# Routing and token scatters in the edge loop, edges and experts in one block

## What was changed

- `Routing` does what the last block did at its start, for one batch of tiles at a time: two tiles per round in rounds 4 to 12 of the edge loop, then four, then the last three. Expert counts are carried from batch to batch. Each batch's tokens are scattered as soon as its places are known.
- Normalised rows go straight to `rows_all`, and `Wo` reads the turned sums in place, so the ScalarE copies `keep` and `agg_copy` go. In the last round and behind it, the pairs' remaining steps are ordered anew.
- The edge phase, its skipped second version and the experts share one block. The weights of experts 0 and 1 are loaded in the last quads, into the space of the edge rows.
- The eight experts are written out. `W1` and ReLU take 391 columns, the last chunk of an expert 7 rows. The transposes of the next expert stand between the second and third chunk of `W2`, whose products wait for one ReLU each.

```diff
+    def sums_of(self, c, k, n):
+        return self.agg[:, k, n, :] if self.copies else self.v["agg_turned"][:, k, (2 * c + n) * P:(2 * c + n + 1) * P]
+    def normed(self, c):
+        return self.hn if self.copies else self.v["rows_all"][:, 2 * c:2 * c + 2, :]
...
+class Routing:
...
+    BATCHES = [(2 * n, 2 * n + 2) for n in range(NR - 4)] + [(2 * NR - 8, 2 * NR - 4), (2 * NR - 4, REAL_TILES)]
...
+    def highest(self, d, n):
+        lo, hi = self.BATCHES[n]
+        w, own = hi - lo, Own(d, self.own, self.links(n))
+        logits = self.v["logits"][:, lo:hi, :]
+        ready(d, self.put_ready, n)
+        own.link(d.tensor_reduce(self.best[:, 0:w], logits, AX.X, ALU.max))
+        d.tensor_tensor(self.shown[:, 0:w, :], logits, self.widen(self.best, w), ALU.subtract).then_inc(self.shifted, 1)
+    def choose(self, d, n):
+        lo, hi = self.BATCHES[n]
+        w, own = hi - lo, Own(d, self.own, self.links(n) + 1)
+        shown, probs, hot = self.shown[:, 0:w, :], self.probs[:, 0:w, :], self.hot[:, 0:w, :]
+        best, sums, pick, number = self.best[:, 0:w], self.sums[:, 0:w], self.pick[:, 0:w], self.number[:, 0:w, :]
+        d.wait_ge(self.exped, n + 1)
+        own.link(d.tensor_reduce(sums, probs, AX.X, ALU.add))
+        own.link(d.reciprocal(sums, sums))
+        own.link(d.tensor_tensor(probs, probs, self.widen(self.sums, w), ALU.mult))
+        own.link(d.tensor_reduce(best, probs, AX.X, ALU.max))
+        own.link(d.tensor_tensor(shown, probs, self.widen(self.best, w), ALU.is_lt))
+        own.link(d.scalar_tensor_tensor(out=shown, in0=shown, scalar=float(EXPERTS), in1=number, op0=ALU.mult, op1=ALU.add))
+        own.link(d.tensor_reduce(pick, shown, AX.X, ALU.min))
+        own.link(d.tensor_tensor(hot, number, self.widen(self.pick, w), ALU.is_equal))
+        for j in range(w - 1):
+            own.link(d.tensor_tensor(self.carry[:, j + 1, :], self.carry[:, j, :], self.hot[:, j, :], ALU.add))
+        d.sem_inc(self.hot_ready, 1)
+        own.link(d.tensor_copy(self.v["send_all"][:, lo:hi, D:D + 1], best.unsqueeze(2)))
+        own.link(d.tensor_scalar(pick, pick, float(CPAD), -1.0, ALU.mult, ALU.add))
+        own.link(d.tensor_tensor(self.carry[:, w, :], self.carry[:, w - 1, :], self.hot[:, w - 1, :], ALU.add))
...
+    def settle(self, d, n, bank=None):
+        lo, hi = self.BATCHES[n]
+        w, own = hi - lo, Own(d, self.own, self.links(n + 1) - 5)
+        place, pos, off, pick = self.place[:, 0:w, :], self.pos[:, 0:w], self.off[:, 0:w], self.pick[:, 0:w]
+        d.wait_ge(self.place_done, n + 1)
+        own.link(d.tensor_copy(self.carry[:, 0, :], self.carry[:, w, :]))
+        own.link(d.tensor_tensor(place, self.hot[:, 0:w, :], self.counts(bank, w).rearrange("p (t e) -> p t e", e=EXPERTS), ALU.mult))
+        own.link(d.tensor_reduce(pos, place, AX.X, ALU.add))
+        own.link(d.tensor_scalar(off, pos, float(CAP), float(FAR), ALU.is_gt, ALU.mult))
+        own.link(d.tensor_tensor(off, off, pick, ALU.add))
+        d.tensor_tensor(self.put[:, lo:hi], off, pos, ALU.add).then_inc(self.put_ready, 1)
+    def exponents(self, a, n):
+        lo, hi = self.BATCHES[n]
+        w = hi - lo
+        a.wait_ge(self.shifted, n + 1)
+        a.activation(self.probs[:, 0:w, :].rearrange("p t e -> p (t e)"), self.shown[:, 0:w, :].rearrange("p t e -> p (t e)"), ACT.Exp)\
+         .then_inc(self.exped, 1)
+    def places(self, t, n, bank=None):
+        lo, hi = self.BATCHES[n]
+        w = hi - lo
+        t.wait_ge(self.hot_ready, n + 1)
+        ready(t, self.put_ready, n)
+        out = self.counts(bank, w)
+        self.nc.tensor.matmul(out, self.v["upto"][:, :], self.hot[:, 0:w, :].rearrange("p t e -> p (t e)"), start=True, stop=False)
+        self.nc.tensor.matmul(out, self.v["ones"][:, :], self.carry[:, 0:w, :].rearrange("p t e -> p (t e)"), start=False, stop=True)\
+            .then_inc(self.place_done, 1)
+    def scatter(self, g, n):
+        lo, hi = self.BATCHES[n]
+        g.wait_ge(self.put_ready, n + 1)
+        for tile in range(lo, hi):
+            g.indirect_dma_start(self.v["slots"], bass.IndirectOffsetOnAxis(ap=self.put[:, tile:tile + 1], axis=0),
+                                 self.v["send_all"][:, tile, :], None,
+                                 bounds_check=EXPERTS * CPAD - 1, oob_is_err=False).then_inc(self.moved, 16)
...
+                for e in range(2):
+                    sp.wait_ge(sum_done, QUADS_ALL - 3 + 2 * e)
+                    experts.load_first(sp, e)
+                    sp.wait_ge(sum_done, QUADS_ALL - 2 + 2 * e)
+                    experts.load_second(sp, e)
+                    experts.load_biases(sp, e)
...
+                if k == 7 and r >= 4:
+                    route.scatter(g, r - 4)
...
+                for n in range(NR - 4, len(route.BATCHES)):
+                    route.scatter(g, n)
...
+                if k == 3 and r >= 4:
+                    route.places(t, r - 4)
...
+                    if r >= 4:
+                        route.exponents(a, r - 4)
...
-                if at == (5, False) and routed:
-                    pairs.keep(a, r - 3)
...
+                a.activation(route.warm[:, :], pairs.eps[:, :], ACT.Exp)
...
+                if at == (2, False) and r >= 4:
+                    route.choose(d, r - 4)
...
+                    if r + 1 < NR:
+                        d.wait_ge(pairs.logit_done, r - 2)
+                        route.highest(d, r - 3)
+                if k == 3 and r >= 4:
+                    route.settle(d, r - 4)
...
+            sp.wait_ge(route.moved, 16 * REAL_TILES)
+            tokens(0)
+            tokens(1)
+            for e in range(2, EXPERTS):
+                sp.wait_ge(x.y_done, CT * (e - 1))
+                x.load_first(sp, e)
+                x.load_second(sp, e)
+                sp.wait_ge(x.guarded, CT * (e - 1))
+                x.load_biases(sp, e)
+                tokens(e)
...
+                    n = LIVE[c]
+                    d.wait_ge(x.y_done, CT * e + c + 1)
+                    one = ans[0:n, h, c, :]
+                    d.tensor_tensor(one, banks[4 + c % 2][0:n, 0:D], x.b2[0:n, h, :], ALU.add).then_inc(x.ans_ready, 1)
...
+        @block.tensor
+        def _(t):
+            def turn(e):
+                t.wait_ge(x.load_in[e % 2], LOADS * (e // 2 + 1))
+                ready(t, x.c_copied, KB * e)
+                for k in range(KB):
+                    for c in range(CT):
+                        last = nc.tensor.transpose(banks[k][:, c * P:(c + 1) * P], rows[:, e % 2, c, k * P:(k + 1) * P], ident[:, :])
+                    last.then_inc(x.turned, 1)
+            turn(0)
+            for e in range(EXPERTS):
+                h = e % 2
+                t.wait_ge(x.c_copied, KB * (e + 1))
+                for f in range(FC):
+                    ready(t, x.m_ready, FC * e + f - 1)
                     for k in range(KB):
-                        a.wait_ge(turned, r * (2 * KB) + (KB * h + k + 1))
-                        a.activation(cols[:, k, :], banks[k][:, :], ACT.Copy).then_inc(c_copied, 1)
+                        last = nc.tensor.matmul(banks[2 + f % 2][:, 0:CAP], x.w1[h][:, k, f * P:(f + 1) * P], cols[:, h, k, 0:CAP],
+                                                start=(k == 0), stop=(k == KB - 1))
+                    last.then_inc(x.m_done, 1)
+                for c in range(CT):
+                    n = LIVE[c]
+                    ready(t, x.ans_ready, CT * e + c - 1)
                     for f in range(FC):
-                        a.wait_ge(m_done, r * (2 * FC) + (FC * h + f + 1))
-                        a.activation(mid[:, f, :], banks[2 + f % 2][:, :], ACT.Relu, bias=b1s[:, h, f:f + 1])\
-                         .then_inc(m_ready, 1)
-        @block.tensor
-        def _(t_):
-            t_.wait_ge(hot_ready, 1)
-            n = TILES * EXPERTS
-            nc.tensor.matmul(banks[0][:, 0:n], upto[:, :], hot[:, :, :].rearrange("p t e -> p (t e)"), start=True, stop=False)
-            nc.tensor.matmul(banks[0][:, 0:n], ones[:, :], running[:, :, :].rearrange("p t e -> p (t e)"), start=False, stop=True)\
-              .then_inc(place_done, 1)
-            t_.wait_ge(put_ready, 1)
-            with t_.Fori(0, EXPERTS // 2) as r:
-                for h in range(2):
-                    t_.wait_ge(load_in[h], r * 80 + 80)
-                    for k in range(KB):
-                        for c in range(CT):
-                            last = nc.tensor.transpose(banks[k][:, c * P:(c + 1) * P], rows[:, h, c, k * P:(k + 1) * P], ident[:, :])
-                        last.then_inc(turned, 1)
-                    t_.wait_ge(c_copied, r * (2 * KB) + KB * (h + 1))
-                    for f in range(FC):
-                        if f >= 2:
-                            t_.wait_ge(m_ready, r * (2 * FC) + (FC * h + f - 1))
-                        for k in range(KB):
```

(89 more changed lines are left out.)

386 lines of the change are left out of this document (197 added, 189 removed).

## The computation

```python
edge_index = jnp.stack([src, dst])
xn = _layernorm(x, axis=-1)
x = x + _L0_gnn_ref(xn, edge_index, edge_weight, edge_attr_64, ...) + _L0_mix_ref(xn[None], ...)[0]
x = x + _L0_ffn_ref(_layernorm(x, axis=-1)[None], ...)[0]

def _L0_ffn_ref(h, gate_w, gate_b, w1, b1, w2, b2):
    ...
    C = max(1, math.ceil(CAPACITY_FACTOR * T / E))
    x = h.reshape(T, D)
    logits = x @ gate_w + gate_b
    probs = jax.nn.softmax(logits, axis=-1)
    idx = jnp.argmax(probs, axis=-1)
    prb = jnp.take_along_axis(probs, idx[:, None], axis=1)[:, 0]
    one_hot = jax.nn.one_hot(idx, E, dtype=jnp.float32)
    pos = (jnp.cumsum(one_hot, axis=0) * one_hot).sum(-1).astype(jnp.int32) - 1
    kept = pos < C
    pos_safe = jnp.where(kept, pos, C)
    buf = jnp.zeros((E, C, D), dtype=h.dtype).at[idx, pos_safe].set(x, mode='drop')
    hmid = jax.nn.relu(jnp.einsum('ecd,edf->ecf', buf, w1) + b1[:, None, :])
    ybuf = jnp.einsum('ecf,efd->ecd', hmid, w2) + b2[:, None, :]
    ...
```

## The kernel as it stood

| | before |
|---|---|
| median of 3 runs | 1316.74 us (1316.32 to 1317.34) |
| the profiled execution, its own time | 1314.12 us |
| its span | 1312.4 us |
| mean granted TensorE clock | 0.942 of full speed |
| busy: PE, DVE, ACT, POOL | 1125.2, 856.3, 595.9, 605.6 us |
| first W1 product of the experts, in the span | 1049.10 us |

### Its profile

How to read it: one execution, slowest core, us unless ns; L and a number is a source line. 1 busy time by engine, 2 the same in 40 slices (tenths; PEclk the granted TensorE clock), 3 DMA queues, 4 the chain that set the end, 5 groups by cost and what they waited for, 6 DMA issues and landing times. The chain is left out here.

```text
span 1312.4 us, 19674 instructions
## 1 busy us (share of the span) xinstructions
PE 1125.2 (86%) x5692; PEld 688.7 (52%) x5692; DVE 856.3 (65%) x2357; ACT 595.9 (45%) x1482; POOL 605.6 (46%) x592
## 2 busy tenths in 40 slices
PE   5999969898989999998989898989970099999994
PEld 4777635454545555554546454544550066666663
DVE  4877567878787887868686868787743034433333
ACT  2454336656655565656565556556530022222220
POOL 2444377666655465656454656556402512222221
PEclk9999979999999999999999999999975599999997
DMA  9674377777776766777676767777604204444421
GB/s 273 202 244 147 121 218 202 212 214 223 222 215 211 211 198 195 204 206 215 198 226 194 213 186 214 202 220 209 182 16 159 62 6 103 101 116 128 124 39 16
DMA packets 134655, 224.71 MB, mean 171 GB/s; under 512 B 31078, under 2 KB 87268, under 8 KB 134552
## 3 DMA queue, kind: packets, MB, share of 16 engines
q0 software_dynamic: 39088, 114.90, 32.2%
q1 hardware_dynamic: 95464, 108.61, 27.2%
HBM read 191.25 MB, written 33.87 MB: 172 GB/s over the span
## 5 line engine op out<-in xcount | busy, mean ns | idle before, releaser
L994 POOL DMA_INDIRECT f_kv<-kv_table,f_idx x416 | 461.3, 1109 | 314.1 <-PE bank L1044 157.7
L1160 ACT ACTIVATE f_dkv<-bank 128x512 f32<-128x512 f32 x416 | 225.2, 593 | 182.8 <-PE bank L1028 182.4
L1258 DVE TENSOR_TENSOR f_kv<-f_kv,f_dkv 128x2048 f32<-128x2048 f32 x104 | 237.4, 2283 | 81.7 <-ACT f_dkv L1160 64.0
L1028 PE MATMUL bank<-w_side,f_attr 64*128 64x512 f32 x832 | 222.8, 612 | 0.0
L1264 DVE CUSTOM_DVE_ANT_0 f_kv<-bank,f_kv 128x256 f32<-128x256 f32 x416 | 151.7, 421 | 3.6
L1800 POOL DMA_INDIRECT out_rows<-x_ans,x_target x32 | 52.4, 1638 | 211.0 <-DVEq L1882 130.5
L1044 PE MATMUL bank<-f_kv,f_give 128*64 128x256 f32 x832 | 118.9, 408 | 18.4 <-DVE f_agg_turned L1252 18.2
L1920 PE MATMUL bank<-x_cols,x_w 128*128 128x512 f32 x256 | 114.9, 607 | 5.9 <-ACT x_cols L1894 5.9
L1928 PE MATMUL bank<-x_w,x_mid 128*128 128x256 f32 x512 | 112.6, 381 | 6.8 <-ACT x_mid L1897 6.8
L1928 PEld LDWEIGHTS bank<-x_w,x_mid 128*128 128x128 f32 x512 | 96.6, 190 | 26.2 <-issue 13.4
L1152 ACT ACTIVATE f_give<-f_give,f_gate 128x64 f32<-128x64 f32 x416 | 109.8, 344 | 0.2 <-DVE f_gate L1244 0.2
(11 more groups left out here) (221 smaller groups left out, 1680.3 us busy)
## 6 DMA issues: line engine op xcount, KB each, us to landing
f_row<-in_dst_row SPq DMA_DIRECT2D x52, 504.0 KB
x_w<-in_e_w SPq DMA_DIRECT2D x16, 1024.0 KB, 7.7
f_attr<-in_attr_pair SPq DMA_DIRECT2D x52, 256.0 KB
f_kv<-kv_table,f_idx POOLq DMA_INDIRECT x416, 4.7
f_window<-parts_table SPq DMA_DIRECT2D x104, 63.0 KB
kv_table<-n_kv SPq DMA_DIRECT2D x25, 256.0 KB, 2.0
parts_table<-n_parts SPq DMA_DIRECT2D x25, 192.0 KB, 2.0
slots<-n_zeros SPq DMA_DIRECT2D x16, 258.0 KB, 3.7
```

Of the source, the lines that this page charges most:

```text
L994: g.indirect_dma_start(kv[:, (place % RING) * QUAD + j, :], None, kv_table, bass.IndirectOffsetOnAxis(ap=idx[:, (place // 2) % RING, (plac ...
L1028: nc.tensor.matmul(out_, attr[part, (n // 2) % 2, at:at + P], w[part, :], start=False, stop=True).then_inc(proj_done, 1)
L1160: a.activation(dkv[:, (n % 2) * QUAD + j, :], banks[PROJ_BANKS[j]][:, :], ACT.Silu).then_inc(silu_done, 1)
L1258: d.tensor_tensor(here, here, dkv[:, (n % 2) * QUAD:(n % 2 + 1) * QUAD, :], ALU.mult).then_inc(mul_done, 1)
```

## A guess before measuring

The edge loop, with TensorE fullest, sets the time up to the experts; then TensorE is nearly all of the transition and experts. 1316.7 - 49 - 38 - 1 + 15 = 1244 us, range 1222 to 1270, 8 times in 10.

## Measured

New time over old: 0.9905, so faster.

| | before | after |
|---|---|---|
| median | 1316.92 us (1316.32 to 1317.34, 4 runs) | 1304.58 us (1302.39 to 1306.04, 4 runs) |
| the profiled execution, its own time | 1314.12 us | 1302.39 us |
| its span | 1312.4 us | 1300.7 us |
| mean granted TensorE clock | 0.942 | 0.945 |

The ratio is 0.9905, with a 95% interval of 0.9888 to 0.9922: 0.95% less time, where 5.5% was forecast. The time lies 35 us above the top of the range.

The account below looks back on a forecast made before the run.

Parts of the forecast that it names:

- The transition, 49 us saved: Between last logits and first W1 products: W1 starts near 1000 instead of 1049.10, saving 49 us.
- The experts, 38 us saved: Eight experts: W1-to-W1 step falls from 30.54 to 25.8 us, 4.7 less each, 38 us over eight.
- 1 for the last scatter: End of the experts: the last scatter, of seven rows, may give 1 us more.
- 391 columns in place of 512: Experts' W1: with 391 columns in place of 512 it takes 10.7 us, against 14.02 before.
- transposes inside W2: Experts: the transposes now stand inside W2, at an estimated 1.0 us.
- both gaps: Experts: gaps of 1.61 us between W2 and next W1, and 0.79 between W1 and W2, close.
- The edge loop, 15 us charged: Nine routed rounds of the edge loop: added small work partly hides, charged 1.7 us a round, 15 us.
- TensorE's 8% and VectorE's 19% of free time: Edge loop: TensorE has 8% free and VectorE 19%, so part of the added routing work hides.
- The named way to slower: Edge loop: in-order chain hides nothing, nine rounds pay 104 us in all, ending near 1333 us; chance of slower 0.04.

## Looking back

### Why the prediction was wrong

The forecast was 1244 us, from 1222 to 1270; measured were 1304.58. Its terms, one by one:

- **The transition, 49 us saved: right.** From the last addition into the sums to the first W1 product the kernel took 85.1 us before and 33.9 after, 51.1 less. The single routing of all tiles, 22 of 25 scatters and the meeting of engines between blocks are off the path. Its parts hold as well: from the last logits to W1 were 18.0 us, where 20 were estimated, and the logits come 4.7 us sooner behind the last addition.
- **The experts, 38 us saved, and 1 for the last scatter: a mis-sized term.** The step from one expert's W1 to the next went from 30.54 to 27.81 us, 2.7 less and not 4.7, and the experts as a whole gave 21.7 us. The failed term is "391 columns in place of 512": ceil(1.25 x 3125 / 8) is 489. W1 took 13.12 us, against 14.02 before; 10.7 was forecast. The rest of that term held: transposes inside W2 cost 0.87 us (1.0 was estimated), and both gaps closed. (The gap given as 0.79 us is 0.83 by the rows; it changes nothing.) The tail gave nothing; the last scatter has 105 rows and not 7. This accounts for 17 us of the miss.
- **The edge loop, 15 us charged: the step that failed.** The loop grew by 61.1 us. The prediction took TensorE's 8% and VectorE's 19% of free time as room in which small work hides, and charged 1.7 us a round for the remainder, a figure worked out from no row. Free time on an engine says nothing of where the added work stands. The loop lost 6.9 us in each of eight routed rounds (61.4 to 68.3), practically all of it in three of the eight steps from quad to quad, and nothing where the scatters are issued.

**The main cause of the small gain** is that the routing was put in front of work for which TensorE waits, at two places of each of nine rounds. First, the exponential stands on ScalarE between square roots and a copy for TensorE, and brings a third table load of 1.28 us; with a linear function there (which gives another output), the load was gone and the kernel took 1280.25 us, 24 less. Second, the twelve choosing operations stand on VectorE ahead of the gates, 2.8 us long; put behind the gates in the same slot, with nothing else changed, the kernel took 1273.72 us, 31 less. With the linear function and the routing in slots 5 to 7 it took 1253.42 us, and the routed rounds 61.5 us, as long as before the change, with all the routing and all the scatters still in them. So neither the amount of VectorE work nor the scatters make the loss; the places of the exponential and of the choosing operations do. (The changed kernel was not timed again beside these three; differences from its 1304.58 us are good to a few us. And two ScalarE copies fell away with the change, whose worth was not measured.)

The waits are one part of the cost and the clock is the other. Over the eight routed rounds TensorE was idle for 30.2 us more than before and busy for 24.8 us more, at a mean granted clock of 0.92 against 0.97; with the linear function and the routing in slots 5 to 7 both came back, to within 3 us, and the clock to 0.97. In one round looked at, the clock was 0.56 of full speed over some microseconds behind each of the two longer waits, mostly its lower level. In all eight rounds eight `Wo` products took 3.38 to 3.51 us instead of 1.95, and the eight edge sums of one slot 1.98 us, which had taken 1.08 in three of them and 1.62 to 1.86 in five. With the choosing operations behind the gates that wait fell from 4.79 to 2.20 us, but the edge sums still took 1.87 to 1.92 us in five rounds. The Trainium skill, "TensorE: Matmul & The Clock Gate", section "HAM oscillation — how this bites in real kernels", describes matmul bursts that run at the lower clock after waits, again and again. This trace agrees, at two places of the round looked at, and by the `Wo` products' median of 610 ns over the kernel, against 379 before.

The Trainium skill, "ScalarE: Activation LUTs", section "Table sets: the hidden batching unit", says to do all calls of one table set before switching to another, and names exp and sqrt as of different sets. This trace agrees: in each routed round a load of 1.28 us stands between the two. The Trainium skill, "ScalarE: Activation LUTs", section "What ACT_TABLE_LOAD costs", gives about 1283 ns for the load, as here, and with a drain about 2.66 us for a switch; here an activation follows the load directly (load at 565.08, activation at 566.38), so the shorter figure holds.

The named way to slower was that the loop's in-order chain hides nothing, at 11.5 us a round for all the added work and 104 us in all. It had the chain right, which the main forecast left out, but not how it costs: 6.9 us a round were lost, from two places, and in other places the same work was hidden. The three stretches as measured make the whole difference of the two spans: 61.1 - 51.1 - 21.7 = -11.7 us.

### What to carry to other kernels

Before small work is put into an engine's written-out order, find in the timeline which operation behind the chosen place another engine waits for; put the work behind that operation. Here the same twelve operations cost about 31 us more ahead of the gates than behind them. A busy share under 100% says how much could hide, not where, and an activation function of another table set costs its load again in every pass of the loop. And work out a size from its formula before a term is built on it.

### What had not been expected of the hardware

- A wait longer by 1.43 us (1.82 instead of 0.39) cost as much again behind it: the `Wo` products took 3.40 us instead of 1.95. The wait alone does not decide it: with the choosing operations behind the gates, four rounds had a wait of only 0.8 us there and the products still took 3.2; with the routing in slots 5 to 7 and the table load kept, they took 1.95 us in four rounds of eight, behind waits of 0.24 to 0.56.
- About thirty microseconds are in the order of operations alone: 1304.58 and 1273.72 us for the same operations on each engine.
- The kernel with the choosing behind the gates and the one with the routing in slots 5 to 7 varied from run to run (1265.50 to 1278.28, and 1270.44 to 1280.53 us) more than the changed kernel had (1302.39 to 1306.04). But the kernel before did so too on that occasion (1311.33 to 1319.74), and in the two profiles a round without routing was already 3 us longer than in the changed kernel's (55.3 against 52.3 us, and 60.1 against 56.9). So the later places are not shown to be the cause.
